# Four graph layers in one kernel: the fourth layer's loop with nine 800-column products, four PSUM banks for them, and 3.6 of 25 columns looked up by matmul

**Profile.** The page is one execution under the profiler, slowest core; times in us unless marked ns, Lnnn a source line. Parts: engine busy times, 40 slices in busy tenths (PEclk is TensorE's granted clock), DMA queues, the critical chain, the costliest instruction groups (busy, mean ns, idle before and its releaser), DMA issues.

```text
span 15148.0 us, 163549 instructions
## 1 busy us (share of the span) xinstructions
PE 10868.4 (72%) x46407; PEld 8596.8 (57%) x46407; DVE 12545.9 (83%) x15779; ACT 3296.5 (22%) x3678; POOL 11272.9 (74%) x10446
## 2 busy tenths in 40 slices
PE   7888888882555555555469999999477777777774
PEld 6777777771444444444358888888344444444442
DVE  8999999994888888888888888888677777777775
ACT  2222222220333333332222222222100000000000
POOL 6777777776777777777767777777777777767764
PEclk9999999995777777777779999999788888888887
DMA  3223333221222222222222222222111111111111
GB/s 96 72 82 86 87 86 83 75 77 40 71 70 71 70 70 70 69 69 70 55 54 57 57 55 55 60 58 57 38 42 43 42 43 44 41 44 41 44 39 28
DMA packets 804938, 912.35 MB, mean 60 GB/s; under 512 B 378156, under 2 KB 619796, under 8 KB 804648
## 3 DMA queue, kind: packets, MB, share of 16 engines
q1 hardware_dynamic: 381232, 428.79, 10.4%
q0 software_dynamic: 334144, 173.32, 8.1%
q10 hardware_dynamic: 89400, 308.84, 5.1%
HBM read 589.71 MB, written 320.30 MB: 60 GB/s over the span
## 4 chain that ended last, share of the span: by engine, by line
POOL 37%; issue 22%; PE 20%; DVE 19%; ACT 1%; DVEq 1%; DMA 0%; POOLq 0%; SPq 0%; ACTq 0%
POOL rows L401 35%; PE acc L609 9%; PE bank L535 8%; DVE rows L737 4%; POOL outs L411 2%; PE bank L602 2%; DVE work L1024 2%; DVE work L1100 2%; DVE outs L1027 1%; DVE work L1094 1%; DVE work L819 1%; PE acc L560 1%; DVE work L830 1%; DVE work L828 1%; DVE tile_rows L731 1%
## 5 line engine op out<-in xcount | busy, mean ns | idle before, releaser
L401 POOL DMA_INDIRECT rows<-h_table,idx x9950 | 10788.9, 1084 | 3487.0 <-issue 3363.3
L535 PE MATMUL bank<-h_parts,one_hot 128*128 128x448 f32 x35980 | 8110.7, 387 | 627.3 <-ACT one_hot L440 626.7
L535 PEld LDWEIGHTS bank<-h_parts,one_hot 128*128 128x128 f32 x35980 | 7144.9, 200 | 1620.1 <-issue 898.0
L440 ACT ACTIVATE one_hot<-bit_hot 128x896 fp32r<-128x896 bf16 x1977 | 1852.2, 950 | 6383.5 <-DVE bit_hot L710 6380.6
L609 PE MATMUL acc<-work,bd_t 128*128 128x400 f32 x4500 | 2109.7, 563 | 948.5 <-DVE work L1100 948.5
L737 DVE TENSOR_REDUCE rows<-tile_rows 128x32 f32<-128x448 f32 x2570 | 2484.7, 967 | 0.0
L1100 DVE TENSOR_TENSOR work<-bank,work 128x400 f32<-128x400 f32 x2250 | 1220.3, 570 | 970.0 <-PE bank L602 936.9
L731 DVE TENSOR_TENSOR tile_rows<-bank,h_mask 128x448 f32<-128x448 f32 x2570 | 1598.5, 622 | 385.3 <-PE bank L535 109.1
L609 PEld LDWEIGHTS acc<-work,bd_t 128*128 128x128 f32 x4500 | 890.0, 212 | 1639.0 <-DVE work L1100 1140.5
L584 PE MATMUL acc<-work,group_ones 128*128 128x400 f32 x500 | 379.4, 914 | 1487.5 <-DVE work L962 1487.5
L710 DVE TENSOR_TENSOR bit_hot<-keys,target 128x896 bf16<-128x896 int16 x1977 | 1218.1, 616 | 8.8 <-issue 8.0
(11 more groups left out here) (175 smaller groups left out, 6311.1 us busy)
## 6 DMA issues: line engine op xcount, KB each, us to landing
rows<-h_table,idx POOLq DMA_INDIRECT x9950
sums<-outs ACTq DMA_DIRECT2D x375, 400.0 KB, 2.5
dwin<-keep_rows SPq DMA_DIRECT2D x1500, 100.0 KB
attn<-outs ACTq DMA_DIRECT2D x125, 800.0 KB, 3.3
dwin<-dst_w SPq DMA_DIRECT2D x500, 100.1 KB
edge_in<-pattern_c SPq DMA_DIRECT2D x125, 400.0 KB
q_edges<-work ACTq DMA_DIRECT2D x25, 2000.0 KB
edge_in<-q_edges SPq DMA_DIRECT2D x125, 400.0 KB
```

The source lines that it names most:

```text
L401: nc.gpsimd.indirect_dma_start(out=rows[:, r, j * D:(j + 1) * D], out_offset=None, in_=h_table[:, :], in_offset=bass.IndirectOffsetOnAxis( ...
L440: nc.scalar.activation(one_hots[i % TILE_BUFS[l]][:, :, :], bit_hots[i % BIT_BUFS[l]], ACT.Copy).then_inc(one_hot_cast, 1)
L535: last = nc.tensor.matmul(tile_banks[b][:, 0:H0 * D], one_hots[b][:, h1, :], h_parts[:, part, h1 * H0 * D:(h1 + 1) * H0 * D], start=(h1 == ...
```

**Starting point.**

| what | value |
|---|---|
| time, median of 3 runs | 15153.92 us (15137.23 to 15158.28) |
| profiled execution, its time / its span | 15150.03 us / 15148.0 us |
| busy over the span: PE, DVE, ACT, POOL | 72%, 83%, 22%, 74% |
| mean granted TensorE clock, 7600 to 10800 us (third loop) / 11100 to 15000 us (fourth loop) | 0.93 / 0.86 |
| busy from 7600 to 10800 us: PE, DVE, POOL | 2749.02, 2703.66, 2430.68 us |
| busy from 11100 to 15000 us: PE, DVE, POOL | 2849.84, 2824.97, 2726.88 us |
| one pick (DVE, page): mask and multiply, next compare, reduce | 622, 616, 967 ns |
| the split of the nine numbers (DVE, four operations of 128x225, 12000 to 14000 us) | 381, 402, 420, 396 ns |
| its transpose (DVE, L1076, page) | 3902 ns |
| scan (L1024), transpose of the message (L1027), page | 1911, 1696 ns |
| `spread` matmul of 400 columns (L602), 12000 to 14000 us | 357 ns |

**Computes.**

```python
def layer2(X, W, src, dst):
    agg = segment_sum(X[src], dst, num_segments=N)
    return agg @ W

def layer3(node, edge_index, sh0, sh1, sh2, W):        # sh: 1 + 3 + 5 = 9 numbers per edge
    src = node[edge_index[0]]                          # 32 numbers per edge
    for idx, (le, ln, lo) in enumerate(COMBOS):
        base = einsum('ijk,ei,emj->emk', CG[le, ln, lo], sh[le], feats[ln])
        msg[lo] += einsum('io,eik->eok', W[idx], base)
    # summed over the edges of each target
# each layer: h = relu(layernorm(x)); x = x + layer(h)
```

**Modification.** In the fourth loop each of the nine products is made once for 800 columns, over a pair of PSUM banks (two pairs). The first two products of the next chunk are issued before the scan and between the scan and the transpose of the message. The scan reads PSUM directly, in two halves, and ScalarE's copy is gone. TensorE looks up (4, 3, 4, 3, 4) columns per chunk of a turn instead of 2. The split of the nine numbers moves into the third loop, its result is stored in DRAM in a layout that needs no transpose and is loaded by a DMA in the fourth. The last turn is written out apart.

```diff
-PE_COLS = ((7, 7, 7, 7, 8), (4,) * RING, (7, 7, 7, 7, 8), (2,) * RING)
+PE_COLS = ((7, 7, 7, 7, 8), (4,) * RING, (7, 7, 7, 7, 8), (4, 3, 4, 3, 4))
...
-        banks = [ctx.enter_context(nc.psum_tensor(f"bank{b}", [P, 512], F32)) for b in range(6)]
-        bcast = banks[0:3]
-        tile_banks = banks[3:6] + banks[0:2]
+        bank_rows = ctx.enter_context(nc.psum_tensor("bank_rows", [P, 6, 512], F32))
+        banks = [bank_rows[:, b, :] for b in range(6)]
+        bcast = [bank_rows[:, 2 * b:2 * b + 2, 0:HALF] for b in range(2)]
+        tile_banks = [banks[4], banks[5], banks[3], banks[0], banks[1]]
...
# SyncE, fourth loop
+                            sp.wait_ge(bcast_ready, t * (RING * SH) + (r * SH + START))
+                            sp.dma_start(shT[r], sh_split[c].rearrange("o k (g e) -> (o k g) e", e=CH)).then_inc(shT_loaded[r], 16)
...
# ScalarE, third loop
+                    act.wait_ge(sh_made, t * RING + (r + 1))
+                    act.dma_start(sh_split[...].rearrange("o k (p e) -> (o p) k e", p=P), sh_parts).then_inc(sh_stored, 16)
                     cast_next(2, t, r, range(PE_MAX))
...
# ScalarE, fourth loop
                     cast_next(3, t, r, range(PE_MAX))
-                    act.wait_ge(weighted_used[2], t * (6 * RING) + (6 * r + 6 + START))
-                    nc.scalar.activation(s_sb.rearrange("p (a c) -> p a c", a=2), acc[:, :, 0:HALF], ACT.Copy).then_inc(msg_copied, 1)
                     store(3, t, r, sums_chunks, CH)
...
# TensorE, fourth loop
-            with pe.Fori(0, NCH) as c:
-                gather_next(3, c, range(1))
-                for n in range(3):
-                    spread(c, n)
-                for n in range(2 * SH):
-                    couple(c, n)
-                    if n == 2:
-                        gather_next(3, c, [1])
-                    if n + 3 < 2 * SH:
-                        spread(c, n + 3)
+            with pe.Fori(0, TURNS) as t:
+                for r in range(RING):
+                    ahead = tiles(3, r + 1, range(PE_MAX))
+                    spread(t, r, 0)
+                    spread(t, r, 1)
+                    gather_tile(3, t, ahead[0], per_turn[3])
+                    for n in range(SH):
+                        couple(t, r, n)          # two matmuls of 400 columns
+                        if n + 2 < SH:
+                            spread(t, r, n + 2)  # two matmuls of 400 columns
+                        if n % 2 and n // 2 + 1 < len(ahead):
+                            gather_tile(3, t, ahead[n // 2 + 1], per_turn[3])
...
# VectorE, third loop, ahead of the picks
+                    then(nc.vector.tensor_copy(sh_parts[:, 0, :], sh_f))
+                    nc.vector.tensor_tensor(sh_rest, sh_f, sh_parts[:, 0, :], ALU.subtract).then_inc(edge_used[r], 1)
+                    then(nc.vector.tensor_copy(sh_parts[:, 1, :], sh_rest))
+                    then(nc.vector.tensor_tensor(sh_parts[:, 2, :], sh_rest, sh_parts[:, 1, :], ALU.subtract))
+                    v.sem_inc(sh_made, 1)
                     pick_next(2, t, r, range(PE_MAX))
...
# VectorE, fourth loop
+            def weigh(t, r, n):
+                at = r * SH + n
+                v.wait_ge(bcast_ready, t * (RING * SH) + (at + 1 + SPREAD_START))
+                v.wait_ge(weighted_used, t * (RING * SH) + (at + START))
+                nc.vector.tensor_tensor(weighted[n % 3].rearrange("p (a c) -> p a c", a=2), bcast[n % 2],
+                                        hT.rearrange("p (a c) -> p a c", a=2), ALU.mult).then_inc(weighted_ready, 1)
+            def tensor_product(t, r):
+                ahead = tiles(3, r + 1, range(PE_MAX))
+                for n in range(2, SH):
+                    if n % 2 == 0 and n // 2 - 1 < len(ahead):
+                        pick(3, t, ahead[n // 2 - 1])
+                    weigh(t, r, n)
+            def scan_messages(t, r):             # waits for the last couple
+                for a in range(2):
+                    nc.vector.tensor_tensor_scan(O[:, half_a], keeps[r][:, half_a], acc[:, a, 0:HALF], carried,
+                                                 ALU.mult, ALU.add).then_inc(msg_scanned, 1)
+            with v.Fori(0, TURNS - 1) as t:
                 for r in range(RING):
+                    tensor_product(t, r)
+                    next_rows(t, r)              # wait for the next chunk's gathers, transpose them
+                    weigh(t, r + 1, 0)
+                    scan_messages(t, r)
+                    weigh(t, r + 1, 1)
+                    turn_messages(t, r)
```

More of the change, by code:

```diff
@@ L62 @@
 HALF = CH // 2
+SH_ROWS = G * 3 * SH
+SPREAD_START = SH * (RING - 1) + START
 M_COL, Z_COL = D, D + D // 2
@@ L79, in gnn_kernel @@
     assert NCH % RING == 0 and KT % PT == 0 and all(sum(PE_COLS[l]) % b[l] == 0 for l in range(LAYERS) for b in (TILE_BUFS, BIT_BUFS))
-    assert all(len(set(PE_COLS[l])) == 1 and PE_COLS[l][0] % TILE_BUFS[l] == 0 for l in (1, 3))
+    assert all(len(set(PE_COLS[l])) == 1 and PE_COLS[l][0] % TILE_BUFS[l] == 0 for l in (1,))
     h_table = nc.dram_tensor("h_table", [N_PAD, D], F32, kind="Internal").ap()
@@ L87, in gnn_kernel @@
     keep_rows = nc.dram_tensor("keep_rows", [NCH, G, CH], F32, kind="Internal").ap()
+    sh_split = nc.dram_tensor("sh_split", [NCH, 3, G * SH * CH], BF16, kind="Internal").ap()
     sums = nc.dram_tensor("sums", [E, D], F32, kind="Internal").ap()
@@ L140, in gnn_kernel @@
         mx = sb("mx", [P, CH + 1])
-        sh_parts, shT = u[:, 0:CH // 2].bitcast(BF16), u[:, CH // 2:CH].bitcast(BF16)
-        sh_rest = d[:, 0:J * SH].rearrange("p (j c) -> p j c", c=SH)
+        sh_parts = u[:, :].bitcast(BF16)[:, 0:3 * J * SH].rearrange("p (k e) -> p k e", k=3)
+        sh_rest = d[:, 0:J * SH]
+        shT = [row[0:SH_ROWS, h * HALF:(h + 1) * HALF].bitcast(BF16) for row in (u, d, Z) for h in range(2)][0:RING]
         rise = qT
@@ L208, in gnn_kernel @@
         mx_ready, rise_ready, mz_m_ready = sem("mx_ready"), sem("rise_ready"), sem("mz_m_ready")
-        shT_ready = sem("shT_ready")
-        bcast_ready, weighted_ready, weighted_used = sems("bcast_ready", 3), sems("weighted_ready", 3), sems("weighted_used", 3)
-        msg_copied = sem("msg_copied")
+        sh_made, sh_stored, shT_loaded = sem("sh_made"), sem("sh_stored"), sems("shT_loaded")
+        bcast_ready, weighted_ready, weighted_used = sem("bcast_ready"), sem("weighted_ready"), sem("weighted_used")
+        msg_scanned = sem("msg_scanned")
         mask_made = sem("mask_made")
@@ L229, in use, with gathers @@
             return t + (l * TURNS + 1 + more)
-        def gathers(l, t, r):
+        def gathers(l, t, r, more=0):
             each = 16 * (J - PE_COLS[l][r])
-            return t * each + (each + (16 * TURNS * (J - PE_COLS[l - 2][r]) if l >= 2 else 0))
+            return t * each + (each * (1 + more) + (16 * TURNS * (J - PE_COLS[l - 2][r]) if l >= 2 else 0))
         per_turn = [sum(c) for c in PE_COLS]
@@ L314, in _ @@
                     sp.wait_ge(keep_stored, 16 * NCH + START)
+                if l == 3:
+                    sp.wait_ge(sh_stored, 16 * NCH + START)
                 load_keys(l, None, 0)
@@ L340, in _ @@
                             sp.dma_start(edge_in[:, r, :], q_chunks[c].rearrange("o p c -> (o p) c")).then_inc(edge_loaded[r], 16)
-                        if l == 3:
+                        if l == 2:
                             sp.wait_ge(edge_used[r], t + (TURNS + START))
                             sp.dma_start(edge_in[:, r, 0:J * SH], sh_c[c].rearrange("o p c -> (o p) c")).then_inc(edge_loaded[r], 16)
+                        if l == 3:
+                            sp.wait_ge(bcast_ready, t * (RING * SH) + (r * SH + START))
+                            sp.dma_start(shT[r], sh_split[c].rearrange("o k (g e) -> (o k g) e", e=CH)).then_inc(shT_loaded[r], 16)
                         sp.wait_ge(one_hot_made, tile_no(one_hot_base, l, t, first_tile(l, max(r - 2, 0)) + START))
                         load_keys(l, t, r + 2)
-                if l == 3:
-                    sp.wait_ge(edge_used[0], 2 * TURNS + START)
-                    sp.dma_start(edge_in[:, 0, 0:J * SH], sh_c[NCH]).then_inc(edge_loaded[0], 16)
                 for r in range(RING):
@@ L417, in _ @@
         def _(act):
-            for s in (*outs_stored, score_copied, msg_copied, keep_stored):
+            for s in (*outs_stored, score_copied, msg_scanned, keep_stored, sh_stored):
                 act.sem_inc(s, START)
@@ L498, in _ @@
                 for r in range(RING):
+                    act.wait_ge(sh_made, t * RING + (r + 1))
+                    act.dma_start(sh_split[bass.ds(t * RING + r, 1)].rearrange("o k (p e) -> (o p) k e", p=P), sh_parts).then_inc(sh_stored, 16)
                     cast_next(2, t, r, range(PE_MAX))
@@ L515, in _ @@
         def _(pe):
-            for s in weighted_used:
-                pe.sem_inc(s, START)
+            pe.sem_inc(weighted_used, 2 + START)
```

(104 more changed lines are left out.)

**Outcome.** The kernel now needs 5.1% less time.

The changed kernel takes 14383.52 us (14368.64 to 14392.46, median of 8 runs) against 15151.05 us before in the same runs (8): the ratio is 0.9492 with a 95% interval of 0.9482 to 0.9502, 767.5 us less. The profiled execution spans 14372.6 us.

A forecast was written before the change was run, and what follows sets the result against it. The prediction took VectorE with TensorE to bound the old fourth loop, and GpSimd nearly level with TensorE to bound the changed one at 29.0 us a chunk. 15154 - 490 (fourth loop) + 50 (third) gave about 14715 us, between 14600 and 14890.

The forecast's parts named there:

- The old pace set by VectorE and TensorE: Fourth loop before the change: the VectorE and TensorE chain, not GpSimd, sets the pace, at 33.0 us a chunk.
- 0.6 us of friction: Changed fourth loop: allowance between nearly level GpSimd (28.4 us) and TensorE (27.5 us), giving 29.0 us a chunk.
- the prediction's own prices: TensorE, changed fourth loop: 18 couples at 0.73 us, 18 spreads at 0.17 us, 3.6 tiles at 3.1 us; some 27.5 us.
- The third loop would pay 50 us: Third loop: four moved operations cost 1.6 us plus gaps and just fit; 0.4 us a chunk allowed, 50 us.
- The way to a slower kernel: Fourth loop: TensorE over 33 us a chunk at lower clock, third loop losing 1 us; about 15250 us, slower 0.04.
- the long gather: Fourth loop: one gather per chunk takes 2.65 us against 0.94 us; 1.6 us a chunk kept in GpSimd's forecast time.
- the prediction's own sum: Whole kernel: 4.0 us times 125 less, put at about 490 us, then 15154 - 490 + 50, about 14715 us.

**Why the prediction fell short.**

The way was foretold and the size was not: about 14715 us was predicted, 14383.5 us measured, 332 us less and below the range. In the loops the gain was 754 us in the fourth and 12 us in the third, where some 490 us less and 50 us more had been put.

**The main cause of the gain.** The chain of VectorE and TensorE set the old fourth loop's pace: 4162 us from its first gather to the fetch of the sums behind it, 33.3 us a chunk. The change brings this chain under GpSimd's own time, and GpSimd then runs without a stop, at 26.95 us a chunk and 3409 us in all. With the split and its transpose alone left out of the old loop the kernel took 14746 us, 390 us less, and GpSimd's stops went from 245 us to 0. With the whole change but the old 2 columns it took 14612.5 us, 524 us less than the kernel before in the same group of runs (15136 us); the columns, from 2 to 3.6, bring another 229 us. Since GpSimd no longer stopped once the split was gone, the rest of the change was worth 133 us at 2 columns, and 102 us of this are gathers no longer held up by VectorE. That it also makes room for the 1.6 columns is argued and not shown part by part: the joined products and the early start of the next chunk were never undone alone, nor were the columns raised in a kernel that only lacked the split. In the old loop more columns lost time: 4 instead of 2, and nothing else, made it 568 us slower.

**The old pace set by VectorE and TensorE.** Held. With the scan moved to PSUM and nothing else, gathers fell from 1017 to 956 ns on average and the time did not move (ratio 1.0008, 0.9998 to 1.0018); GpSimd's stops took it all, 245 us to 411 us. The prediction's 33.0 us a chunk was 0.3 us low: it is the rate in the middle of the loop and leaves out its ends, where GpSimd first runs chunks ahead and at last stood for 120 us; 125 x 0.3 is about 40 us.

**0.6 us of friction, because GpSimd and TensorE are nearly level.** The levelness was real, the friction was not there. TensorE was put at 27.5 us and took about 26.3 us, busy for 97% of GpSimd's 26.95 us. With 4 columns in every chunk, where it does set the pace, it took 27.3 us, and the prediction's own prices, with 0.4 tiles of 3.1 us more, would give 28.7 us; so these were 1.2 to 1.4 us too high. The granted clock may be one reason: a couple took 512 ns on average at 0.99, and 563 ns in the old loop at 0.86. At 3.6 columns GpSimd never stopped: its idle time in front of a gather was the plain 0.30 us, and a ring of five buffers absorbs what TensorE and VectorE do unevenly. Of the 0.6 us, 0.32 us is there as GpSimd's stand after its last gather (40 us), so from 29.0 to the measured 27.27 us 1.45 us is the gather and 0.28 us the friction, about 35 us.

**The third loop would pay 50 us.** It paid nothing: the four moved operations (282, 404, 311, 404 ns) fill VectorE's wait for the rows, which fell from 162.9 to 12.5 us in 2000 us, and the loop went from 2969.1 to 2956.8 us. The prediction had said that they just fit, and then charged 0.4 us a chunk for them: 50 + 12 = 62 us too much.

**The way to a slower kernel**, a TensorE beyond 33 us a chunk at a lower clock, was far off: TensorE, busy for 97% of this loop where it had been for 73%, was granted 0.99 of its full speed, where it had 0.86. Its sum does not come out either: over 33 us a chunk and 125 us in the third loop give about 15280 us and not 15250.

The terms: 40 us for the old pace, 180 us for the long gather, 35 us for friction, 62 us for the third loop, are 317 of the 332 us. Another 10 us is the prediction's own sum, in which 4.0 us times 125, which is 500 us, stands as 490; the rest is mostly some 9 us that the loops ahead of the third took less, for which no run shows a cause.

**What to carry to other kernels.**

When one instruction in many of the same form takes longer, look at what the other engines execute in just that time before its excess goes into a sum: here it belonged to a neighbour that the change was to alter. When an engine's work is moved off a chain, the new pace is the free-running time of the next engine (its busy time plus its plain issue gap), and with five buffers between them two engines some 3% apart needed no allowance for friction here. A share of work that loses time while another chain sets the pace (+568 us here) can gain once that chain is shorter (-229 us), so try it again after each such step, and stop where the stops of the engine that sets the pace come back (3.6 columns, not 4).

**What the runs showed of the hardware.**

- The long gathers follow a pattern: in the records of the third and fourth loops, each gather that a scan from SBUF holds up ends about 0.75 us after the scan, whenever it began. What is lost depends on where the scan starts within the gathers' rhythm of 1.25 us: in the old fourth loop 1.02 to 1.72 us by tenths of the scans, in its third 0.68 to 1.35 us. With the split left out, the scan fell otherwise into this rhythm (it waited for ScalarE's copy), and the stretch was 127 us instead of 205 us.
- It is the gather that begins during the scan that is held up, not the one that runs when the scan starts: in the old third loop 121 scans started 0.19 us or more into a gather and held none of these up, while all 124 gathers that began 0.1 us or more after a scan's start were held. Closer together it goes either way. In the changed kernel's third loop 20 gathers that began up to 0.09 us after the scan's start ran their usual 0.94 us, and the scan was held up instead, a little: where the gather began 0.05 to 0.09 us after it, it took 1.91 to 1.95 us instead of 1.88 us. In the old kernel with 4 columns, 20 gathers that had begun up to 0.09 us ahead of a scan were held.
- The compare that makes the one-hot also has both inputs in SBUF (616 ns) and does the same on a smaller scale: a gather that it holds up ends 0.81 to 0.82 us after it and takes at most 0.45 us more. In the old third loop the compares cost the gathers 79 us and the scans 112 us, in the changed one 81 and 96 us; GpSimd makes no stop in that loop, but VectorE waits for its rows for only 12.5 us in 2000 there; what it would give to take these holds away was not tried.
- VectorE instructions with one operand in PSUM, the 800-column products too (986 ns), and the transposes left the gathers alone: over the products of the changed kernel the mean excess of the gathers was 0.02 us, over the whole scans of the old one 1.55 us.
- Two half scans from SBUF with some 0.03 us between them cost the gathers 0.35 us a chunk, where a whole one cost 1.55 us: a gather that the first half held up ended 0.75 us after that half, and the second did not hold it again.
